# Eight transformer layers on eight cores: both parts of every norm sum, one product for the squares, new hand-written orders

## The chip, the cores and the metric

The kernel runs on the 8 cores of one Trainium2 chip. Every core runs the same program on its own tokens and nothing passes between cores. The metric is the device time of the slowest core, in microseconds. Over three runs the kernel before took 628.71, 630.19 and 665.82 us (median 630.19).

## The reference, cut to what matters

The input is 2 sequences of 1024 tokens with 128 features. After a layer norm, `xn`, two branches are computed and joined:

```
for i in range(8):                                   # the attention stack
    Q = elu(x @ Wq + bq) + 1;  Kf = elu(x @ Wk + bk) + 1;  V = x @ Wv + bv
    KV = sum over tokens of Kf * V;   sumK = sum over tokens of Kf
    att = Q * KV / (Q * sumK + 1e-6)                 # elementwise, 1024 wide
    y = gelu(att @ Wo + bo)
    x = layer_norm(y + x) * s1 + b1'
    h = gelu(gelu(x @ W1 + b1) @ W2 + b2)
    x = layer_norm(h + x) * s2 + b2'
g = silu(mixture of 32 experts (4 chosen per token) and one shared expert, of xn)
out = input + x * g
```

## The kernel before

Features lie on the 128 partitions and tokens along the free axis. A core holds all 1024 tokens of one sequence, since the sums over tokens need them, in two halves of 512 called a and b; its own 256 tokens come first. In the last layer (LAST, number 7) only the own 256 tokens are carried from the query on, while keys and values still cover all 1024.

A layer has two parts. In the middle part there are 8 blocks j of 128 columns for each half and for each of q, k and v (fills like `q:3_a`); each fill is three TensorE products (high times high, low times high, high times low, lines 502 to 504), since weights and state are split in two parts of the type float32r. ScalarE takes exp of q and k (`exp_q`, `exp_k`), then ln and exp again of the query (`ln_q`, `inv_q`); VectorE finishes the feature maps (`phi_k`, `cut_q`, `phi_q`) and the product with v (`kv`). Then the `out` products follow, eight for a half, in float32 (line 543).

The part between is a chain for each half: `gelu_y` (ScalarE), `sum1` (VectorE), `centre1` (TensorE, subtracts the mean by a product with a matrix), `square1` (ScalarE), `var1` (TensorE, averages the squares by a product), `ln_var1` and `rstd1` (ScalarE), `norm1`, `mid_hi` and `mid_lo` (VectorE), four `up` fills, four `hidden` on ScalarE, four `down`, `gelu_down`, and then the same norm again with a 2 in each name (`sum2` to `norm2`), `state_hi` and `state_lo`, after which the next layer's first q or k fill can start. GELU and exp/ln need different activation tables, so ScalarE loads a table (line 652) at each change.

A float32 product is split for half b alone: `SPLIT_SUMS` and `SPLIT_SQUARES` are both [(0, 1), (1, 1)], pairs of norm and half. A split means two more operations on VectorE, `upper` (a cast, line 1074) and `lower` (a subtraction, line 1078), or `sq_upper` and `sq_lower` for the squares (lines 1083, 1087), and then two float32r products (lines 556 and 557, 568 and 569) in place of one float32 product (line 560, 572), which shows as two records in the profile.

The order of all work on each engine is written by hand in strings: `PE_ORDERS`, `ACT_ORDERS`, `DVE_ORDERS`, `POOL_ORDERS`, one string for layer 0, one (the cycle) for layers 1 to 6, one for the last. A step with "-" belongs to the layer before. An engine works strictly in that order and waits on semaphores. `BANK_STEPS` gives each product its PSUM bank; `wait_bank` makes a fill wait until the last one in its bank has been read.

Beside the layers run the experts (`pair_up`, `pair_tanh`, `pair_sigmoid`, `pair_silu`, `pair_product`, `pair_weigh`: three of 17 pairs in a layer from layer 1), and the routing, 35 small VectorE operations, two for each `route` step. GpSimd scales the next layer's raw weights (`scale_k`, `scale_q`, line 768), and makes their low parts (`split_q`, `split_k`, `split_v`, line 773; `split_up`, line 781) once VectorE has cast the high parts (`upper_q`, `upper_k`, `upper_v`, `upper_up`). `wsum` adds up the scaled output weights. SyncE issues the loads.

Of the kernel before, what the change touches and what calls it, by code (L numbers as in the profile page):

```python
# [43 lines left out]
def recurrent_attention_gated_by_experts(nc: bass.Bass, t: dict, out: bass.AP):  # L44
# [14 lines left out]
    with ExitStack() as c:  # L59
# [119 lines left out]
        SPLIT_SUMS, SPLIT_SQUARES = [(0, 1), (1, 1)], [(0, 1), (1, 1)]  # L179
        ROUTE_PARTS, ROUTE_LAYERS, ROUTE_AT_ONCE = 9, 2, 2  # L180
        ROUTING_STEPS = 28 + OB + EXPERTS.bit_length() - 1

# [3 lines left out]
            first_centre_a first_centre_b first_average_a first_average_b q:0_a k:0_a q:1_a k:1_a k:2_a v:0_a k:3_a  # L186
            q:2_a v:1_a v:2_a q:3_a k:4_a k:5_a k:6_a v:3_a k:7_a v:4_a v:5_a k:0_b k:1_b q:4_a q:5_a k:2_b k:3_b
            v:6_a k:4_b v:7_a q:6_a k:5_b v:0_b v:1_b q:7_a k:6_b v:2_b v:3_b k:7_b q:0_b q:1_b v:4_b v:5_b v:6_b
            q:2_b q:3_b v:7_b q:4_b q:5_b q:6_b out:0_a gate_logits out:1_a q:7_b out:2_a out:3_a out:4_a out:5_a
            out:6_a out:7_a const out:0_b out:1_b out:2_b centre1_a out:3_b var1_a out:4_b out:5_b out:6_b out:7_b  # L190
            up:0_a up:1_a up:2_a centre1_b up:3_a var1_b down:0_a down:1_a down:2_a down:3_a up:0_b up:1_b
        """, """
            up:2_b- up:3_b- centre2_a- down:0_b- var2_a- down:1_b- down:2_b- down:3_b- pair_up:0 turn_weights- k:0_a
            k:1_a v:0_a q:0_a centre2_b- q:1_a k:2_a k:3_a k:4_a var2_b- q:2_a v:1_a q:3_a k:5_a v:2_a q:4_a k:6_a
            k:7_a v:3_a k:0_b v:4_a v:5_a k:1_b k:2_b v:6_a q:5_a k:3_b v:7_a k:4_b q:6_a v:0_b k:5_b k:6_b v:1_b
# [5 lines left out]
            up:2_b- up:3_b- centre2_a- down:0_b- down:1_b- down:2_b- var2_a- down:3_b- experts_out:0 experts_out:1  # L201
            q:0_a k:0_a v:0_a k:1_a centre2_b- experts_out:2 k:2_a q:1_a k:3_a q:2_a var2_b- experts_out:3 v:1_a
            q:3_a k:4_a experts_out:4 k:5_a v:2_a experts_out:5 v:3_a experts_out:6 experts_out:7 v:4_a turn_weights-
            k:6_a k:7_a v:5_a q:4_a k:0_b k:1_b v:6_a k:2_b v:7_a k:3_b k:4_b k:5_b q:5_a v:0_b q:6_a v:1_b k:6_b
            k:7_b v:2_b v:3_b q:7_a v:4_b v:5_b v:6_b v:7_b out:0_a out:1_a out:2_a out:3_a out:4_a out:5_a out:6_a
            out:7_a const centre1_a var1_a up:0_a up:1_a up:2_a up:3_a down:0_a down:1_a down:2_a down:3_a centre2_a
            var2_a
        """)
        ACT_ORDERS = ("""
            upper_first:0 first_square_a first_ln_a first_rstd_a first_square_b upper_first:2 upper_first:1  # L210
            first_ln_b first_rstd_b exp_q:0_a exp_k:0_a exp_q:1_a exp_k:1_a exp_k:2_a upper_first:3 exp_q:2_a
            exp_k:3_a exp_k:4_a exp_k:5_a exp_k:6_a exp_k:7_a exp_q:3_a exp_k:0_b exp_k:1_b exp_q:4_a exp_k:2_b
            exp_k:3_b exp_q:5_a exp_k:4_b exp_q:6_a ln_q:0_a exp_k:5_b ln_q:1_a inv_q:0_a ln_q:2_a exp_k:6_b
            inv_q:1_a inv_q:2_a exp_q:7_a exp_k:7_b ln_q:3_a exp_q:0_b exp_q:1_b ln_q:4_a inv_q:3_a ln_q:5_a
            inv_q:4_a exp_q:2_b ln_q:6_a inv_q:5_a exp_q:3_b ln_q:7_a inv_q:6_a exp_q:4_b inv_q:7_a exp_q:5_b
            ln_q:0_b exp_q:6_b ln_q:1_b inv_q:0_b exp_q:7_b ln_q:2_b inv_q:1_b inv_q:2_b ln_q:3_b ln_q:4_b inv_q:3_b
            prob gelu_y_a ln_q:5_b inv_q:4_b square1_a ln_q:6_b inv_q:5_b inv_q:6_b ln_var1_a ln_q:7_b rstd1_a
            inv_q:7_b gelu_y_b hidden:0_a hidden:1_a hidden:2_a square1_b hidden:3_a ln_var1_b rstd1_b gelu_down_a
            hidden:0_b
        """, """  # L220
            hidden:1_b- hidden:2_b- hidden:3_b- square2_a- ln_var2_a- rstd2_a- gelu_down_b- pair_tanh:0 exp_k:0_a
# [51 lines left out]
            cut_q:7_a phi_q:7_a bias_y sum1_a norm1_a mid_hi_a mid_lo_a sum2_a scale_gate finish  # L273
# [924 lines left out]
```

## Time and profile before

| what | us |
|---|---|
| three runs | 628.71, 630.19, 665.82 |
| the profiled execution, device time | 628.75 |
| its span, slowest core | 626.4 |
| spans of the eight cores | 625.2 to 626.4 |
| busy: TensorE, VectorE, ScalarE, GpSimd | 561.1, 501.7, 479.2, 113.9 |

The profiled execution took 628.75 us, 2.35 us more than its span. All cores are alike, with mean granted TensorE clocks of 0.963 to 0.979. The records of matmuls overlap, since they are pipelined, so the spacing of their starts is what a product costs. TensorE is busy for 90% of the span, but no engine is busy all the time: in the middle of a layer TensorE, and near its end ScalarE, are full, and between layers all wait for one another in turn.

### The profile page before, as it was taken

Reading aid. Unit: us, or ns where it says so; the run is one execution under the profiler, and the core shown is the slowest. Engines: PE = TensorE matmul, PEld = TensorE weight load, DVE = VectorE, ACT = ScalarE, POOL = GpSimd, SP = SyncE. Lnnn points to the kernel's source line nnn. Section 1 sums busy time; section 2 is a strip of 40 time slices with the busy share of each in tenths; the row PEclk is TensorE's granted clock in tenths of the full one; section 3 lists DMA queues with packets and bytes.
Section 4 is the critical chain, followed back from the end, with each engine's and each line's share of the span. In section 5 each row is a group of like instructions: output and inputs, shape, how many; then the busy total and the mean of one; then the engine's idle time right before and its main releaser. Section 6 shows DMA issues by size and latency. Waiting matters only on the chain. (4 is left out here: it accounts for less than half of the span.)

```text
span 626.4 us, 7196 instructions; the slowest of 8 cores (625.2 to 626.4 us)
## 1 busy us (share of the span) xinstructions
PE 561.1 (90%) x1922; PEld 360.7 (58%) x1922; DVE 501.7 (80%) x1227; ACT 479.2 (77%) x749; POOL 113.9 (18%) x116
## 2 busy tenths in 40 slices
PE   3899887998899997999889997999979999799964
PEld 1676446763557745676446763577635776367843
DVE  1999588996799966799678996599965999648962
ACT  3579984698586986869868797787977879667664
POOL 0311040004400043100440013400134001341010
PEclk9799997999899998999999999899998999989987
DMA  7250002000005003300023000320003200300000
GB/s 212 91 182 33 0 20 98 2 1 0 1 20 177 1 8 79 107 2 0 9 75 110 2 1 8 93 93 2 1 8 103 83 2 1 127 4 17 2 0 8
DMA packets 15463, 27.89 MB, mean 45 GB/s; under 512 B 2176, under 2 KB 4672, under 8 KB 15168
## 3 DMA queue, kind: packets, MB, share of 16 engines
q1 hardware_dynamic: 14704, 26.52, 13.8%
q10 hardware_dynamic: 720, 0.93, 0.5%
q8 instruction: 15, 0.25, 0.2%
q14 instruction: 24, 0.20, 0.1%
HBM read 27.27 MB, written 0.16 MB: 44 GB/s over the span
## 5 line engine op out<-in xcount | busy, mean ns | idle before, releaser
L660 ACT ACTIVATE phi_k<-bank,bias_k_exp 128x512 int32<-128x512 f32 x128 | 86.7, 688 | 46.2 <-PE bank L504 44.2
L543 PE MATMUL bank<-query,wo_scaled 128*128 128x512 f32 (+1 forms) x240 | 106.1, 582 | 2.6 <-DVE part_kv L889 1.6
L880 DVE SCALAR_TENSOR_TENSOR phi_k<-bank,bias_k,phi_k 128x512 f32<-128x512 f32 x128 | 93.2, 744 | 1.9 <-ACT phi_k L660 1.7
L669 ACT ACTIVATE query<-bank,table_f 128x512 f32<-128x512 f32 (+1 forms) x120 | 79.9, 673 | 14.7 <-PE bank L504 14.3
L889 DVE CUSTOM_DVE_ANT_0 phi_k<-phi_k,bank 128x512 f32<-128x512 f32 x128 | 85.4, 682 | 0.5 <-PE bank L504 0.5
L674 ACT ACTIVATE query<-query,slope 128x512 f32<-128x512 f32 (+1 forms) x120 | 82.3, 707 | 3.9 <-DVE query L898 2.4
L898 DVE SCALAR_TENSOR_TENSOR query<-bank,bias_q,query 128x512 f32<-128x512 f32 (+1 forms) x120 | 84.9, 726 | 0.5
L543 PEld LDWEIGHTS bank<-query,wo_scaled 128*128 128x128 f32 x240 | 44.6, 190 | 46.3 <-issue 35.4
L678 ACT ACTIVATE query<-query 128x512 f32<-128x512 f32 (+1 forms) x120 | 69.9, 615 | 0.3
L789 POOL TENSOR_TENSOR wo_scaled_sum<-wo_scaled 128x512 f32<-128x512 f32 x8 | 11.0, 1373 | 316.1 <-DVE wo_scaled L932 316.1
L652 ACT ACT_TABLE_LOAD x51 | 65.4, 1283 | 0.9
L502 PE MATMUL bank<-state_h,wk_h 128*128 128x512 f32 x128 | 53.4, 417 | 6.9 <-DVE state_l L1118 6.2
L502 PE MATMUL bank<-state_h,wq_h 128*128 128x512 f32 (+1 forms) x120 | 54.8, 457 | 4.7 <-DVE state_l L965 2.5
L894 DVE TENSOR_SCALAR query<-query 128x512 int32<-128x512 f32 (+1 forms) x120 | 55.0, 467 | 0.6 <-ACT query L669 0.6
L589 PE MATMUL bank<-hidden,ff 128*128 128x512 f32 (+1 forms) x120 | 54.1, 585 | 0.0
L502 PE MATMUL bank<-state_h,wv_h 128*128 128x512 f32 x128 | 52.2, 408 | 2.0 <-DVE part_kv L889 1.6
L503 PE MATMUL bank<-state_h,wk_l 128*128 128x512 f32 x128 | 51.4, 401 | 0.0
L504 PE MATMUL bank<-state_l,wk_h 128*128 128x512 f32 x128 | 51.3, 400 | 0.0
L504 PE MATMUL bank<-state_l,wv_h 128*128 128x512 f32 x128 | 50.9, 397 | 0.0
L503 PE MATMUL bank<-state_h,wv_l 128*128 128x512 f32 x128 | 50.8, 397 | 0.0
L503 PE MATMUL bank<-state_h,wq_l 128*128 128x512 f32 (+1 forms) x120 | 47.2, 393 | 0.0
L504 PE MATMUL bank<-state_l,wq_h 128*128 128x512 f32 (+1 forms) x120 | 47.1, 392 | 0.0
(165 smaller groups left out, 993.8 us busy)
## 6 DMA issues: line engine op xcount, KB each, us to landing
raw_v<-in_wqkv SPq DMA_DIRECT2D x16, 256.0 KB, 3.1
wo<-in_wo SPq DMA_DIRECT2D x16, 256.0 KB, 6.0
raw_k<-in_wqkv SPq DMA_DIRECT2D x15, 256.0 KB, 2.9
raw_q<-in_wqkv SPq DMA_DIRECT2D x14, 256.0 KB, 3.8
...
```

The source lines that it names most:

```text
L502: pe.matmul(o, w_h[m][g][:, cols], state_h[:, at], start=True, stop=False)
L503: pe.matmul(o, w_l[m][g][:, cols], state_h[:, at], start=False, stop=False)
L504: pe.matmul(o, w_h[m][g][:, cols], state_l[:, at], start=False, stop=True).then_inc(ready, 1)
L543: pe.matmul(bank_of(kind, 0, h)[:, 0:n], wg[:, b, :], query[u % RING_Q][:, 0:n], start=(b == 0), stop=(b == CB - 1)).then_inc(out_done[h], 1)
L652: sc.preload_act_table_set(table)
L660: sc.activation(phi_k[u % RING_K][:, :].bitcast(I32), bank_of("k", b, h)[:, :], ACT.Exp, scale=1.0 / K_STEPS, bias=bias_ke[:, layer, b:b + ...
L669: sc.activation(query[u % RING_Q][:, 0:n], bank_of("q", b, h)[:, 0:n], ACT.Exp, scale=1.0 / Q_STEPS, bias=table_f[:, layer, 0, b:b + 1]).t ...
L674: sc.activation(query[u % RING_Q][:, 0:n], query[u % RING_Q][:, 0:n], ACT.Ln, bias=1.0, scale=slope[:, b:b + 1]).then_inc(ln_q_done, 1)
L678: sc.activation(query[u % RING_Q][:, 0:n], query[u % RING_Q][:, 0:n], ACT.Exp, scale=-1.0)\
L880: v.scalar_tensor_tensor(out=place[:, :], in0=bank_of("k", b, h)[:, :], scalar=bias_k1[:, layer, b:b + 1], in1=place[:, :].bitcast(I32), o ...
L889: v.tensor_tensor_reduce(place[:, :], place[:, :], bank_of("v", b, h)[:, :], 1.0, 0.0, ALU.mult, ALU.add, part_kv[:, h, b:b + 1]).then_inc ...
L898: v.scalar_tensor_tensor(out=place, in0=bank_of("q", b, h)[:, 0:n], scalar=bias_q1[:, layer, b:b + 1], in1=place.bitcast(I32), op0=ALU.add ...
```

## The change

It does these things:

1. `SPLIT_SUMS` holds both halves of both norms; `SPLIT_SQUARES` is empty. In the last layer no sum is split.
2. In the last layer `up` is one float32 product of the unsplit weights with the state, in place of three; `mid_hi` writes to a part of `state`, and `mid_lo`, `upper_up` and `split_up` of that layer are gone.
3. All orders are new, and there is one more string: layer 6 has its own, and its end stands in the string of the last layer.
4. New banks.
5. A GpSimd memset of a `zeros` tile (128x512) is added at the start; nothing reads it. Step kinds no order uses any more are taken out of the code.

The core of the diff (of the orders, the cycle's around the norms):

```diff
-        SPLIT_SUMS, SPLIT_SQUARES = [(0, 1), (1, 1)], [(0, 1), (1, 1)]
+        SPLIT_SUMS, SPLIT_SQUARES = [(0, 0), (0, 1), (1, 0), (1, 1)], []
...
 PE_ORDERS, cycle
-            up:2_b- up:3_b- centre2_a- down:0_b- var2_a- down:1_b- down:2_b- down:3_b- pair_up:0 turn_weights- k:0_a
-            k:1_a v:0_a q:0_a centre2_b- q:1_a k:2_a k:3_a k:4_a var2_b- q:2_a v:1_a q:3_a k:5_a v:2_a q:4_a k:6_a
...
-            out:5_b out:6_b out:7_b centre1_a pair_up:1 var1_a centre1_b pair_up:2 var1_b up:0_a up:1_a up:2_a up:3_a
-            down:0_a down:1_a down:2_a down:3_a up:0_b up:1_b
+            up:1_b- up:2_b- up:3_b- centre2_a- turn_weights- down:0_b- var2_a- down:1_b- down:2_b- down:3_b- q:0_a
+            k:0_a q:1_a k:1_a centre2_b- q:2_a v:0_a k:2_a var2_b- v:1_a k:3_a k:4_a k:5_a v:2_a q:3_a v:3_a k:6_a
...
+            out:5_b out:6_b out:7_b centre1_a pair_up:0 var1_a centre1_b pair_up:1 var1_b pair_up:2 up:0_a up:1_a
+            up:2_a up:3_a down:0_a down:1_a down:2_a down:3_a up:0_b
 ACT_ORDERS, cycle
-            hidden:1_b- hidden:2_b- hidden:3_b- square2_a- ln_var2_a- rstd2_a- gelu_down_b- pair_tanh:0 exp_k:0_a
...
-            inv_q:5_b inv_q:6_b ln_q:7_b inv_q:7_b gelu_y_a gelu_y_b square1_a ln_var1_a square1_b rstd1_a ln_var1_b
-            rstd1_b hidden:0_a pair_tanh:1 hidden:1_a hidden:2_a hidden:3_a gelu_down_a pair_tanh:2 hidden:0_b
+            hidden:1_b- hidden:2_b- hidden:3_b- square2_a- ln_var2_a- rstd2_a- gelu_down_b- exp_q:0_a exp_k:0_a
...
+            ln_q:6_b ln_q:7_b inv_q:6_b inv_q:7_b gelu_y_a gelu_y_b square1_a ln_var1_a rstd1_a square1_b ln_var1_b
+            rstd1_b hidden:0_a pair_tanh:0 hidden:1_a hidden:2_a pair_tanh:1 hidden:3_a pair_tanh:2 gelu_down_a
+            hidden:0_b
 DVE_ORDERS, cycle
-            route:3- route:4- route:5- pair_silu:2- pair_product:2- route:6- route:7- route:8- norm2_a- state_hi_a-
...
-            cut_q:7_b phi_q:7_b sum1_a upper_up sum1_b upper1_b lower1_b upper_v:0 upper_q:0 sq_upper1_b norm1_a
-            sq_lower1_b mid_hi_a mid_lo_a norm1_b pair_weigh:1 route:0 upper_q:1 upper_k:0 route:1 pair_sigmoid:1
-            mid_hi_b route:2 pair_weigh:2 mid_lo_b upper_v:1 pair_silu:1 pair_product:1 pair_sigmoid:2 sum2_a
-            upper_k:1
+            sum2_a- upper2_a- lower2_a- pair_silu:2- route:8- pair_product:0- route:0 pair_product:1- weight_columns-
+            upper_v:1- pair_product:2- upper_q:0- norm2_a- state_hi_a- state_lo_a- sum2_b- upper2_b- lower2_b-
...
+            scale_wo:1 phi_q:5_b cut_q:6_b cut_q:7_b phi_q:6_b phi_q:7_b upper_up route:1 bias_y upper_q:1 sum1_a
+            upper1_a lower1_a route:2 route:3 sum1_b upper1_b upper_v:0 lower1_b upper_k:0 norm1_a mid_hi_a mid_lo_a
+            upper_k:1 pair_weigh:0 norm1_b mid_hi_b pair_weigh:1 route:4 route:5 pair_sigmoid:0 mid_lo_b pair_silu:0
+            pair_sigmoid:1 pair_sigmoid:2 pair_silu:1 route:6 route:7 pair_weigh:2
 DVE_ORDERS, layer 0, end
+            sum1_a upper1_a lower1_a sum1_b upper1_b lower1_b route:0 route:1 route:2 norm1_a mid_hi_a mid_lo_a
+            route:3 upper_k:1 halve_biases route:4 upper_q:1 route:5 norm1_b upper_k:0 mid_hi_b route:6 upper_v:0
+            route:7 mid_lo_b
 POOL_ORDERS, cycle
-            split_v:1- split_q:0- split_k:0- split_q:1- split_k:1- split_v:0- wsum split_up scale_k:0 scale_k:1
-            scale_q:1 scale_q:0
+            scale_k:1- scale_q:0- split_k:1- split_q:1- split_k:0- split_v:0- split_v:1- split_q:0- wsum scale_k:0
+            scale_q:1 split_up
 PE_ORDERS, last, from the middle of layer 6's norms
+            down:0_a- down:1_a- down:2_a- down:3_a- up:0_b- up:1_b- up:2_b- down:0_b- centre2_a- up:3_b- down:1_b-
+            var2_a- experts_out:0 down:2_b- experts_out:1 down:3_b- k:0_a q:0_a k:1_a k:2_a experts_out:2 centre2_b-
...
-                    if (k, h) in SPLIT_SUMS:
+                    if (k, h) in SPLIT_SUMS and layer < LAST:
...
+                    if layer == LAST:
+                        if b == 0:
+                            pe.wait_ge(up_in, 16 * LAYERS)
+                            pe.wait_ge(mid_upper[h], LAYERS)
+                        wait_bank(pe, fill)
+                        pe.matmul(o, up[:, cols], state[:, N:N + OWN], start=True, stop=True).then_inc(up_ready[h], 1)
+                        continue
```

## Rows read from the trace of the kernel before

**Rows 1.** Windows between first gelu_y of successive layers: us, busy by engine, clock, DMA

```profile
228.57:306.26 77.69, 72.56 (x248) 46.26 (x247) 64.07 (x154) 62.23 (x98) 15.00 (x14) 0.98 0.13 40
383.96:460.30 76.34, 71.25 (x248) 44.87 (x247) 65.12 (x154) 62.03 (x97) 15.58 (x14) 1.00 0.14 40
```

**Rows 2.** TensorE in time: first fill of layers 0, 1, 3, 5 and 7, with idle before

```profile
20.05 0.80 PE L502 MATMUL bank<-state_h,wq_h 128*128 128x512 f32 x1 [3.82 <-DVE state_l L965]
97.53 0.80 PE L502 MATMUL bank<-state_h,wk_h 128*128 128x512 f32 x1 [5.10 <-DVE state_l L1118]
256.37 0.50 PE L502 MATMUL bank<-state_h,wk_h 128*128 128x512 f32 x1
410.40 0.50 PE L502 MATMUL bank<-state_h,wk_h 128*128 128x512 f32 x1
567.17 0.47 PE L502 MATMUL bank<-state_h,wq_h 128*128 128x256 f32 x1
```

**Rows 3.** TensorE in time, between the parts of layer 4: start, us, operation, idle before

```profile
379.54 5.31 PE L543 MATMUL bank<-query,wo_scaled 128*128 128x512 f32 x12
385.58 1.10 PE L560 MATMUL bank<-y,centre 128*128 128x512 f32 x2 [0.72 <-DVE y L1063]
389.00 0.47 PE L556 MATMUL bank<-part_h,centre 128*128 128x512 f32 x1 [0.44 <-DVE part_l L1078]
392.86 0.47 PE L568 MATMUL bank<-part_h,average 128*128 128x512 f32 x1 [2.30 <-DVE part_l L1087]
393.99 0.47 PE L581 MATMUL bank<-part_h,up_h 128*128 128x512 f32 x1 [0.43 <-issue]
397.00 3.26 PE L589 MATMUL bank<-hidden,ff 128*128 128x512 f32 x7
```

**Rows 4.** The same engine, `up` of half a in layer 2

```profile
238.61 0.77 PE L581 MATMUL bank<-part_h,up_h 128*128 128x512 f32 x1 [0.43 <-issue]
243.04 1.45 PE L589 MATMUL bank<-hidden,ff 128*128 128x512 f32 x3
```

**Rows 5.** ScalarE in time, layer 4

```profile
383.96 0.69 ACT L719 ACTIVATE y<-bank,bias_y 128x512 f32<-128x512 f32 x1
386.71 0.60 ACT L733 ACTIVATE y<-bank 128x512 f32<-128x512 f32 x1 [1.07 <-PE bank L560]
389.73 0.60 ACT L733 ACTIVATE y<-bank 128x512 f32<-128x512 f32 x1 [0.51 <-PE bank L557]
393.59 0.60 ACT L738 ACTIVATE y<-bank 128x512 f32<-128x512 f32 x1 [2.75 <-PE bank L569]
394.88 1.28 ACT L652 ACT_TABLE_LOAD   x1
405.09 0.60 ACT L733 ACTIVATE y<-bank 128x512 f32<-128x512 f32 x1 [0.87 <-PE bank L560]
```

**Rows 6.** Waits in total over the span: engine, line, for whom, us, times, longest

```profile
PE bank L568 <- DVE part_l L1087: 15.9, 7, 3.2
```

**Rows 7.** VectorE in time, layer 4

```profile
386.46 1.37 DVE L1074 CAST part_h<-y 128x512 fp32r<-128x512 f32 x1
391.03 0.42 DVE L1083 CAST part_h<-y 128x512 fp32r<-128x512 f32 x1
392.03 0.68 DVE L1087 TENSOR_TENSOR part_l<-y,part_h 128x512 fp32r<-128x512 f32 x1
402.03 1.78 DVE L1069 SCALAR_TENSOR_TENSOR y<-mid,table_g,y 128x512 f32<-128x512 f32 x1
```

**Rows 8.** GpSimd in time in layer 4, then GpSimd and VectorE in layer 0

```profile
387.52 1.80 POOL L768 TENSOR_SCALAR raw_k<-raw_k 128x512 f32<-128x512 f32 x2
86.55 1.27 POOL L773 TENSOR_TENSOR wv_l<-raw_v,wv_h 128x512 fp32r<-128x512 f32 x1 [25.03 <-DVE wv_h L1128]
86.59 1.26 DVE L822 TENSOR_TENSOR lo<-lo 128x16 f32<-128x16 f32 x1
```

**Rows 9.** TensorE in time, tail of the last layer, 256 columns

```profile
613.58 0.55 PE L581 MATMUL bank<-part_h,up_h 128*128 128x256 f32 x1 [2.39 <-issue]
```

More of the change, by code:

```diff
@@ L176, in recurrent_attention_gated_by_experts @@
         block = c.enter_context(nc.Block())
-        SPLIT_SUMS, SPLIT_SQUARES = [(0, 1), (1, 1)], [(0, 1), (1, 1)]
+        SPLIT_SUMS, SPLIT_SQUARES = [(0, 0), (0, 1), (1, 0), (1, 1)], []
         ROUTE_PARTS, ROUTE_LAYERS, ROUTE_AT_ONCE = 9, 2, 2
         ROUTING_STEPS = 28 + OB + EXPERTS.bit_length() - 1
+        WARM_PASSES = 3
         PE_ORDERS = ("""
[L186 to L191, printed above, removed]
@@ L200, in recurrent_attention_gated_by_experts @@
-        """, """
[L201 to L207, printed above, removed]
+            first_centre_a first_average_a first_centre_b first_average_b k:0_a gate_logits q:0_a v:0_a k:1_a q:1_a
@@ L208, in recurrent_attention_gated_by_experts @@
         """)
         ACT_ORDERS = ("""
[L210 to L218, printed above, removed]
+            upper_first:2 upper_first:1 upper_first:0 first_square_a upper_first:3 first_ln_a first_rstd_a
@@ L245, in recurrent_attention_gated_by_experts @@
-            phi_q:5_a kv:2_b phi_k:6_b phi_k:7_b cut_q:7_a sums:1 phi_q:6_a cut_q:0_b phi_q:7_a kv:3_b phi_q:0_b
-            kv:4_b kv:5_b mean:0 kv:6_b scale_wo:0 cut_q:1_b kv:7_b cut_q:2_b phi_q:1_b mean:1 cut_q:3_b scale_wo:1
-            cut_q:4_b phi_q:2_b phi_q:3_b logits phi_q:4_b cut_q:5_b phi_q:5_b halve_biases route:0 bias_y sum1_a
-            cut_q:6_b cut_q:7_b phi_q:6_b phi_q:7_b norm1_a mid_hi_a mid_lo_a sum1_b upper1_b lower1_b sq_upper1_b
-            sq_lower1_b norm1_b mid_hi_b mid_lo_b upper_q:1 route:1 upper_k:0 sum2_a upper_v:0 upper_q:0 route:2
@@ L265, in recurrent_attention_gated_by_experts @@
[L265 to L273 removed]
+            centre tables split_first:2 split_first:3 upper_up split_first:0 split_first:1 first_norm_a first_hi_a
@@ new lines, in recurrent_attention_gated_by_experts @@
+        """, """
+            upper_q:0- pair_weigh:0- upper_v:0- pair_weigh:1- upper_q:1- mid_hi_b- mid_lo_b- pair_sigmoid:0- route:4-
+            sum2_a- upper2_a- lower2_a- pair_silu:0- pair_sigmoid:1- pair_weigh:2- upper_v:1- pair_product:0-
+            pair_silu:1- pair_product:1- pair_silu:2- upper_k:0- norm2_a- state_hi_a- state_lo_a- sum2_b- upper2_b-
+            lower2_b- pair_weigh:0 phi_k:0_a phi_k:1_a kv:0_a upper_k:1- cut_q:0_a phi_q:0_a phi_k:2_a kv:1_a
+            norm2_b- cut_q:1_a phi_k:3_a phi_k:4_a route:1- kv:2_a phi_q:1_a state_hi_b- route:7- cut_q:2_a phi_k:5_a
+            state_lo_b- kv:3_a phi_q:2_a phi_k:6_a kv:4_a cut_q:3_a phi_k:7_a phi_k:0_b kv:5_a phi_k:1_b phi_q:3_a
+            gate route:2- phi_k:2_b kv:6_a phi_k:3_b cut_q:4_a sums:0 phi_q:4_a kv:7_a kv:0_b phi_k:4_b kv:1_b
+            phi_k:5_b phi_k:6_b kv:2_b phi_k:7_b kv:3_b cut_q:5_a mean:0 kv:4_b sums:1 kv:5_b kv:6_b scale_wo:0
+            kv:7_b phi_q:5_a mean:1 cut_q:6_a scale_wo:1 cut_q:7_a phi_q:6_a phi_q:7_a bias_y sum1_a norm1_a mid_hi_a
+            sum2_a scale_gate finish
```

182 lines of the change are left out of this document (98 added, 84 removed), and 16 rows, old and new, of the table BANK_STEPS.

## The prediction, made before the changed kernel was run

> **What bounds the kernel now.** I read the windows from one layer's first `gelu_y` to the next first. The reader is to see that layer 2 takes 77.69 us and layer 4, with the same work, 76.34, and that the mean clock is the one figure that sets them apart [rows 1]. Then TensorE in time: the next layer begins with its first fill at 256.37 after `gelu_y_a` at 228.57 (27.8 us later), and at 410.40 after 383.96 (26.4 later) [rows 1, 2]. From the first fill to the next `gelu_y_a` it is 306.26 - 256.37 = 49.9 us. So a layer is a middle part of 49.9 us and a chain of 26.4 or 27.8.
>
> The middle part is TensorE's. An `out` product costs 2 x 5.31/12 = 0.885 us [rows 3], a fill of three float32r products at most 0.75 (12 products of `up` in 3.01 us from 393.99 to 397.00, [rows 3]). 48 fills and 16 `out` are at most 36.0 + 14.2 = 50.2 us: nothing is left to win there unless the few remaining waits close.
>
> The chain is where engines wait. In layer 4 TensorE waits 2.30 us at 392.86 for the split squares of half b, and 15.9 us over seven layers [rows 3, 6]; ScalarE waits 2.75 us for the same thing before `ln_var1_b` at 393.59, and the GELU table that `hidden:0_a` needs can only be loaded after `rstd1_b`, at 394.88 [rows 5]. So half b's squares hold up half a. In layer 2 the twelve `up` products after that wait take 243.04 - 238.61 = 4.43 us against 3.01 in layer 4 [rows 3, 4]: a clock at its lower level, 1.2 GHz, for part of them. That is the 1.4 us between the two kinds of layer.
>
> **The chain after the change, in layer 4's times.** T is `gelu_y_a`'s start.
>
> *Splitting the sum of half a.* New on VectorE: cast 0.42 and subtraction 0.68 [rows 7], with the hand-over after `sum1_a` 1.2 us in all. From product to square it is 386.71 - 385.58 = 1.13 us for float32 and 389.73 - 389.00 = 0.73 for the split form [rows 3, 5]: 0.40 back. `square1_a` moves from T+2.75 to T+3.55. The cast before took 1.37 us where GpSimd scaled weights (387.52) and 0.42 where it did not [rows 7, 8]. The new GpSimd order puts `scale_k:0`, `scale_q:1` behind `wsum`, in the middle part, and `upper_up` now stands before `bias_y`, so `split_up` and the other two scalings run from about T-3 to T+0.2; then GpSimd waits for `upper_k:1`. I take the clean durations; the other end is +1.25 us.
>
> The Trainium skill, SBUF — State Buffer, section "SBUF: two separate sides", says that VectorE and GpSimd share a port pair as an exclusive lock, so whoever comes second is blocked for the whole instruction. The trace agrees at 386.46 and 86.59 [rows 7, 8]. By it four more SBUF-only operations per layer would speak against the change, at up to 1.3 us each.
>
> *One product for the squares of half b.* ScalarE: `square1_a` 0.6, table 1.28, ln 0.6: `rstd1_a` ends at T+6.7. `square1_b` follows, once `centre1_b` is there (its parts are ready at about T+5.0). `var1_b` in float32 takes 1.13 from start to `ln_var1_b`, which comes at T+8.5, against 393.59 - 383.96 = T+9.63 before [rows 5]. `hidden:0_a`, a table load later, starts at T+11.1 against T+12.2. Work of TensorE: per layer two sums change to the cheap form and two squares to the dear one, +/-0.4 each, net nothing.
>
> *From hidden to centre2.* All three `pair_tanh` (0.4 each) now stand here, two before `hidden:3_a`, which ends at T+14.3 (before T+15.0); the last `down` of half a and so `gelu_down_a` come at T+15.5 (before T+16.8). `sum2_a` took 1.78 us at 402.03 [rows 7], which I put down to GpSimd's splits, as in layer 0 [rows 8]. In the new order four splits run from about T+9.3 to T+14.5, which holds up `mid_hi_b`, `pair_weigh` and `pair_sigmoid` by 1.25 us each; VectorE is through at T+16.85, so 0.65 us is lost. Then sum, cast and subtraction: `centre2_a` at T+18.95, `square2_a` at T+19.7, against 405.09 = T+21.1 [rows 5]. From there to the first fill it was 5.3 us and stays so, since `pair_product` and `upper_v` end before `norm2_a`. The first fill comes at T+25.0, where it was T+26.4 or T+27.8: 1.4 us in layer 4 and, if the clock holds, 2.8 in layers 2, 3 and 5.
>
> **The clock** is the largest uncertain term. Layer 4 kept 2.4 GHz through the same pattern in which layer 2 fell to 1.2 [rows 1, 3, 4]. Now TensorE's wait of 2.3 us becomes about 1.0 with a `pair_up` on either side, against a gap before `centre1_a` that grows from 0.7 to about 1.9. I take it that the clock holds. The Trainium skill, TensorE: Matmul & The Clock Gate, section "What's actually happening", says that the default state is throttled and that activity releases it, and that the moment varies from run to run. By that, too, closing the long wait favours the high level without securing it in each layer.
>
> **The middle part.** In it the split squares of b go from VectorE (-1.1 us, not its bound) and `var2_b` costs TensorE 0.4 more, `centre2_a` and `centre2_b` none: +0.3 per layer. The new orders and banks can't be read off the trace. Nothing before shows more than a microsecond to win in a layer; a bank that comes free late costs as much. I take 0, with +/-1 us a layer as its bounds.
>
> **Layers 0 and 1** carry the routing. In layer 0 before, TensorE waited 5.1 us for layer 1's first fill at 97.53 [rows 2], as small VectorE operations took 1.26 us each beside splits [rows 8]. After, `route:3` to `route:7` stand between `mid_lo_a` and `mid_lo_b`, again beside splits: `norm1_b` comes at T+14.5, and its bank holds `down:0_a`, which would be ready at T+11.8; `mid_lo_b` at T+20 delays `up:0_b`. The chain is about 28.3 us. The middle part begins about 0.7 later, as `split_first:1` is ahead of `first_norm_a` (the two `upper_first` ahead of `first_square_a` are covered by the wait for `up`), and lasts about 49.3, as it has no norm in it. `out` of both halves is now interleaved, which before kept half b eight products behind. Layer 0's first fill was at 20.05 [rows 2]: 20.05 + 0.7 + 49.3 + 28.3 = 98.3, where layer 1's was 97.5: +0.8. Layer 1: 158.84 - 77.7 = 81.1 us before, from 97.53 to 256.37 [rows 2]. After: middle part 51.3 (a low clock at its start), chain 25.0 + 2.1 for four `route` steps ahead of `sum2_a`: 78.4, so -2.7.
>
> **Layers 6 and 7.** Layer 6 took 567.17 - 410.40 - 77.7 = 79.1 us, so its chain 29.2 [rows 2]. After: 25.0, and `experts_out:0` and `:1` ahead of the first fill, about 0.9 beyond what they fill: 25.9, so -3.3. From 567.17 to the end it is 59.2 us; less split squares, `upper_up` and a clear GpSimd give -1.5. In the tail, `up` on 256 columns ran at the low clock, twelve products in 2.70 us from 613.58 [rows 9]. Four float32 products have four times the columns of one such product: 3.6 us at the same level against 2.7, or half that if the clock has risen, less 0.5 for `mid_lo`. I take +0.3, bounds -0.8 and +0.6.
>
> **The sum.** +0.8 - 2.7 - 3 x 2.8 - 1.4 - 3.3 - 1.5 + 0.3 = -16.2; +0.3 of the middle part in layers 1 to 6 is +1.8: -14.4. The profiled execution took 628.75 us, 2.35 more than its span of 626.4, and is one of the two close runs (628.71, 630.19); the median is 630.19. 628.75 - 14.4 gives 614 us.
>
> **The rivals.**
>
> 1. *The clock falls all the same.* For it: the same pattern gave both levels, and the gap before `centre1_a` grows. Against it: the longest wait is halved. 1.4 us back in layers 2, 3 and 5, in 1 and 6 as much: 614 + 7 = 621.
> 2. *The middle part takes the gain.* VectorE is busy 64 of 77.7 us [rows 1]; if a bank or a `phi_q` comes late, TensorE waits. At +1 to +1.5 us in each of seven layers it is 621 to 625.
> 3. *Slower: VectorE becomes the bound of the chain.* If GpSimd's scalings do not end by T but lie on the cast and subtraction of half a in both norms, each of four operations costs 1.25 more, 5 us a layer, less the 2.8 of before: +2.2 for seven layers, 15 us, beside losing the 14 of the sum: 628.75 + 15 = 644. It decides from about 2 us per layer on. Against it: GpSimd has 15 us of work in 77.7 [rows 1] and its order keeps clear of them.
> 4. *Better than read*: the waits left in the middle part close too, 1 us a layer: 607.
>
> **How the numbers follow.** My forecast with its spread (607 to 618) has 0.50, rival 4 0.12, rival 1 0.17, rival 2 0.16, rival 3 0.05. The range reaches from 604 to 627, leaving out rival 3 and the ends of 4 and 2. Two per cent, about what a measurement of this kernel can tell from no change, lies at 617.6 below the median: rival 4, nine tenths of the forecast and a small part of rival 1 are faster, 0.58; slower by over 2% is part of rival 3, 0.04; the rest is 0.38.
>
> **What would show it.** `ln_var1_b` at T+8.5 and `hidden:0_a` at T+11.1; TensorE's wait ahead of `var1_b` near 1 us, not 2.3; casts after `sum1_a` and `sum2_a` at 0.42; first fills at T+25; twelve `up` in 3.0 us in every layer; layers of 75 us; layer 1's first fill still near 98. I am wrong if these casts last over 1 us, if the clock falls in most layers, or if first fill to `gelu_y_a` lasts over 51 us.

## The result, and the profile after

The changed kernel takes 606.78 us (median of four runs, the lowest 603.2, the profiled one 607.18), the kernel before 629.55 beside it: ratio 0.9624, 95% interval 0.9566 to 0.9681. The prediction was 614 (604 to 627). In one of the four, 618.86 us, the cores of one die ran at a lower clock than in the others, and every ratio here leaves such runs out. The profiled execution had a span of 604.5 us. Its page:

```profile
span 604.5 us, 7184 instructions; the slowest of 8 cores (596.5 to 604.5 us)
PE 553.5 (92%) x1918; PEld 355.1 (59%) x1918; DVE 507.4 (84%) x1225; ACT 475.9 (79%) x747; POOL 109.0 (18%) x116
DVE 41%; PE 28%; ACT 15%; issue 10%; DMA 4%; SPq 1%; DVEq 0%; ACTq 0%
```

The last row is the chain that ended last, by engine. Two things stand out: two cores (4 and 7) are 4 to 8 us behind the others, and DMA loads hold 4% of the chain, half of it the load `w<-in_w`. That load also holds back the two cores, as shown below.

The windows of layers 2 and 4, the columns as in [rows 1]:

```profile
221.36:294.55 73.19, 70.78 (x247) 44.94 (x246) 66.64 (x154) 62.41 (x98) 14.37 (x14) 1.00 0.14 42
367.74:440.95 73.21, 70.79 (x247) 44.96 (x246) 66.66 (x154) 62.43 (x97) 13.62 (x13) 1.00 0.14 42
```

Both layers now take 73.2 us at a granted clock of 1.00, where they took 77.69 and 76.34. TensorE's busy time per layer fell by 0.5 to 1.8 us, VectorE's rose by 1.5 to 2.6.

TensorE in time: the first fills of layers 1, 2, 3, 5 and 7 (as [rows 2]), and in between the sums, squares and `up` of layer 4 (as [rows 3]):

```profile
99.05 0.50 PE L539 MATMUL bank<-state_h,wq_h 128*128 128x512 f32 x1 [0.90 <-DVE state_l L1133]
173.25 0.50 PE L539 MATMUL bank<-state_h,wq_h 128*128 128x512 f32 x1 [0.87 <-DVE state_l L1133]
246.45 0.50 PE L539 MATMUL bank<-state_h,wq_h 128*128 128x512 f32 x1 [0.90 <-DVE state_l L1133]
370.55 0.47 PE L593 MATMUL bank<-part_h,centre 128*128 128x512 f32 x1 [0.44 <-DVE part_l L1097]
375.08 1.10 PE L609 MATMUL bank<-y,average 128*128 128x512 f32 x2 [0.29 <-ACT y L777]
376.69 0.59 PE L625 MATMUL bank<-part_h,up_h 128*128 128x512 f32 x1
379.69 3.63 PE L633 MATMUL bank<-hidden,ff 128*128 128x512 f32 x8
386.78 0.47 PE L593 MATMUL bank<-part_h,centre 128*128 128x512 f32 x1 [0.39 <-DVE part_l L1097]
392.84 0.50 PE L539 MATMUL bank<-state_h,wq_h 128*128 128x512 f32 x1 [0.90 <-DVE state_l L1133]
545.74 0.80 PE L539 MATMUL bank<-state_h,wk_h 128*128 128x512 f32 x1
```

ScalarE in the same layer (as [rows 5]); T, the start of `gelu_y_a`, is 367.74:

```profile
367.74 0.69 ACT L763 ACTIVATE y<-bank,bias_y 128x512 f32<-128x512 f32 x1
370.21 0.69 ACT L763 ACTIVATE y<-bank,bias_y 128x512 f32<-128x512 f32 x1 [1.78 <-PE bank L580]
371.29 0.60 ACT L777 ACTIVATE y<-bank 128x512 f32<-128x512 f32 x1 [0.39 <-PE bank L594]
376.22 0.60 ACT L782 ACTIVATE y<-bank 128x512 f32<-128x512 f32 x1 [1.28 <-PE bank L609]
378.79 0.69 ACT L768 ACTIVATE hidden<-bank,table_g 128x512 f32<-128x512 f32 x1
383.36 0.69 ACT L772 ACTIVATE y<-bank,table_g 128x512 f32<-128x512 f32 x1 [1.05 <-PE bank L633]
387.53 0.60 ACT L777 ACTIVATE y<-bank 128x512 f32<-128x512 f32 x1 [0.41 <-PE bank L594]
```

The wait of 2.30 us ahead of half b's squares is 0.29 (about 1.0 was forecast), and twelve products of `up` take 3.00 us (376.69 to 379.69) at 2.4 GHz. The second row is new in kind: `gelu_y_b` waits 1.78 us for TensorE's last `out`. For the same reason TensorE idles only 0.44 us ahead of `centre1_a`, where a gap of about 1.9 was forecast: it is still at the `out` products while VectorE casts and subtracts. VectorE's casts of half a's sums, in norm 1 and norm 2, and a cast of half b beside a split on GpSimd:

```profile
369.25 0.43 DVE L1093 CAST part_h<-y 128x512 fp32r<-128x512 f32 x1
378.30 1.61 DVE L1118 TENSOR_SCALAR part_h<-mid,table_g 128x512 fp32r<-128x512 f32 x1
385.48 0.43 DVE L1093 CAST part_h<-y 128x512 fp32r<-128x512 f32 x1
```

**The ledger.** By core 4's first fills, the last column adds up to 604.5 - 626.4 = -21.9:

| part | predicted | measured |
|---|---|---|
| to layer 1's first fill | +0.8 | 99.05 - 97.53 = +1.5 |
| layer 1 | -2.4 | 74.20 - 80.91 = -6.7 |
| layers 2, 3, 5 | -2.5 each | -4.7, -4.5, -5.1 |
| layer 4 | -1.1 | -3.1 |
| layer 6 | -3.0 | 80.31 - 79.07 = +1.2 |
| layer 7 with its tail | -1.2 | 58.8 - 59.2 = -0.5 |

(The predicted ones hold the +0.3 of the middle part.) The ordinary layers gave 2 us more than forecast, and layer 6 gave nothing on this core. On core 0, which does not wait for the load below, layer 6 takes 74.4 us, 4.7 less than before.

**Layer 6.** SyncE's issues and TensorE on core 4:

```profile
524.32 0.51 SPq L470 DMA_DIRECT2D spread<-expert_weights  x1
524.88 0.47 SPq L498 DMA_DIRECT2D w<-in_w  x1
```

```profile
538.58 1.19 PE L660 MATMUL bank<-cw_t,b 32*128 32x256 f32 x2 [2.87 <-DMA w<-in_w]
539.70 1.22 PE L661 MATMUL bank<-expert_hidden,w 128*128 128x256 f32 x2
```

SyncE's order has the last `spread` load ahead of `w2`, the experts' second weights. That load waits for a `pair_weigh` which the new VectorE order puts after `gelu_y_a`, so `w2` is issued 11.8 us after it (524.88 - 513.11); before it was 3.6 (541.61 - 538.00). The 1088 KB land 13.5 us later on this core, after TensorE has come to `experts_out:0`; before, they were there 15 us ahead of it (issue at 541.61, landing 7.4 us later, first use at 564.48). TensorE waits 2.87 us here, 2.78 on core 7, 0.64 on core 1 and not at all on core 0, and on core 4 the next products run at 1.2 GHz.

### The profile page after: what moved, and what is told of

It is laid out like the page before. It is cut to its first block, busy times and chain, and to the rows that moved or that the text cites. A ratio compares the mean times of both kernels' runs of the same rounds, so it can differ in the third digit from the quotient of the medians.

```text
span 604.5 us, 7184 instructions; the slowest of 8 cores (596.5 to 604.5 us)
## 1 busy us (share of the span) xinstructions
PE 553.5 (92%) x1918; PEld 355.1 (59%) x1918; DVE 507.4 (84%) x1225; ACT 475.9 (79%) x747; POOL 109.0 (18%) x116
## 4 chain that ended last, share of the span: by engine, by line
DVE 41%; PE 28%; ACT 15%; issue 10%; DMA 4%; SPq 1%; DVEq 0%; ACTq 0%
DVE phi_k L903 8%; DVE query L921 7%; DVE phi_k L912 6%; PE bank L539 5%; DVE query L917 4%; PE bank L541 4%; PE bank L540 4%; PE bank L580 4%; ACT L696 3%; PE bank L609 2%; DMA w<-in_w 2%; PE bank L633 2%; ACT y L787 2%; ACT y L782 2%; ACT query L718 2%
## 5 line engine op out<-in xcount | busy, mean ns | idle before, releaser
L580 PE MATMUL bank<-query,wo_scaled 128*128 128x512 f32 (+1 forms) x240 | 104.3, 584 | 1.3 <-DVE part_kv L912 0.8
L718 ACT ACTIVATE query<-query,slope 128x512 f32<-128x512 f32 (+1 forms) x120 | 79.9, 711 | 2.0 <-DVE query L921 2.0
L696 ACT ACT_TABLE_LOAD x49 | 62.9, 1283 | 0.9
L633 PE MATMUL bank<-hidden,ff 128*128 128x512 f32 (+1 forms) x120 | 55.8, 597 | 1.5 <-DVE mid L1107 1.5
L539 PE MATMUL bank<-state_h,wq_h 128*128 128x512 f32 (+1 forms) x120 | 50.0, 417 | 6.4 <-DVE state_l L1133 4.5
L541 PE MATMUL bank<-state_l,wk_h 128*128 128x512 f32 x128 | 51.1, 399 | 0.0
L541 PE MATMUL bank<-state_l,wv_h 128*128 128x512 f32 x128 | 50.8, 397 | 0.0
```

The lines of the kernel that those rows point to most:

```text
L539: pe.matmul(o, w_h[m][g][:, cols], state_h[:, at], start=True, stop=False)
L541: pe.matmul(o, w_h[m][g][:, cols], state_l[:, at], start=False, stop=True).then_inc(ready, 1)
L580: pe.matmul(bank_of(kind, 0, h)[:, 0:n], wg[:, b, :], query[u % RING_Q][:, 0:n], start=(b == 0), stop=(b == CB - 1)).then_inc(out_done[h], 1)
L696: sc.preload_act_table_set(table)
L718: sc.activation(query[u % RING_Q][:, 0:n], query[u % RING_Q][:, 0:n], ACT.Ln, bias=1.0, scale=slope[:, b:b + 1]).then_inc(ln_q_done, 1)
```

## The experiments

My theory after the result had three parts: that the late `w2` cost some 5 us, that the splits made the chain, and that the rest of the gain came from the middle part. One table serves all: layer 3 or 4 on core 4, in us.

| kernel | first fill to `gelu_y_a` | first fill to last `out` | `gelu_y_a` to first fill | layer |
|---|---|---|---|---|
| before | 49.9 | 50.8 | 26.4 or 27.8 | 76.3 or 77.7 |
| old orders, squares in one (e10) | 50.1 | 51.0 | 25.6 | 75.7 |
| old orders, both (e3) | 50.1 | 51.0 | 27.6 or 29.1 | 77.7 or 79.2 |
| new orders, old splits (e2) | 49.2 | 51.6 | 25.5 | 74.7 |
| new orders, squares in one (e9) | 48.1 | 50.5 | 24.6 | 72.7 |
| new orders, both: the change (also e1) | 48.1 | 50.5 | 25.1 | 73.2 |

### w2's load early

```
             layer LAST-1, ahead of the last load_spread on SyncE:
+                sp.wait_ge(pair_up, PAIRS + 1)
+                sp.dma_start(w2, t["w2"]).then_inc(w2_in, 16)
             layer LAST: the same two lines taken out
```

> The changed kernel, with one edit on SyncE: the load of the experts' second weights (w2) is issued before the last spread load instead of behind it. In the changed kernel the slowest core waits 2.87 us for w2 ahead of the first expert product, since the load is issued at gelu_y_a + 11.8 us, behind a spread load that waits for a pair_weigh which the new order has moved; on cores 4 and 7 it takes 13.5 us and TensorE's clock falls in the wait. Theory (a wait for a DMA that the new order has made late): issued about 5 us earlier, no core waits for it, layer 6's chain falls from 32.6 us to about 27 on the slowest core, the cores draw together near 597, and the time is 601 us. Rival (the load is slow because all cores read at once, wherever it stands): 607 us as the changed kernel.

Measured (e1): 601.92 us, ratio 0.9549 (0.9534 to 0.9564), all cores' spans within 596.7 and 599.6.

```profile
520.19 0.33 SPq L513 DMA_DIRECT2D w<-in_w  x1
```

```profile
535.77 0.69 PE L659 MATMUL bank<-cw_t,b 32*128 32x256 f32 x2
539.97 0.79 PE L538 MATMUL bank<-state_h,wk_h 128*128 128x512 f32 x1
```

No wait is left on any core; the load lands 5.8 us after its issue on core 4, where it took 13.5, and layer 6's chain is 539.97 - 513.22 = 26.75 us instead of 32.6. So the late `w2` is what layer 6 lost. It is worth 4.9 us of the median, and 1 to 5 against the single runs of the changed kernel (603.2 to 607.18), in which the load was not equally late. Of the kernels below that start from the change, e5, e7, e8, e9, e11 and e12 have this repair; e2 has not.

### New orders with the old splits

```
-SPLIT_SUMS, SPLIT_SQUARES = [(0, 0), (0, 1), (1, 0), (1, 1)], []
+SPLIT_SUMS, SPLIT_SQUARES = [(0, 1), (1, 1)], [(0, 1), (1, 1)]
 (upper/lower of half a out of VectorE's orders; sq_upper/sq_lower of b behind norm1_a,
  and behind cut_q:2_a or phi_q:1_a; the late w2 as in the change)
```

> The changed kernel with the old splits: sums split for half b alone, squares of half b in two parts, in the new orders. Theory (the new orders carry the gain, the splits move work of equal size): square1_a 0.8 us earlier, ln_var1_b 0.4 us later at gelu_y_a + 8.9, centre2_a 0.7 earlier, a chain of 24.8 us where it is 25.1; VectorE has the same count of operations; 606 us, between 603 and 610. Rival (splitting all sums and no squares carries the gain): the wait ahead of var1_b is back at over 2 us and the low clock with it, 2.5 us a layer, 622 us.

Measured (e2): 620.06 us, ratio 0.9842 (0.9826 to 0.9858). My theory, that the orders bring nearly all and the splits little, missed. In an ordinary layer the chain is 0.4 longer than the change's, the middle part 1.1 us:

```profile
404.87 0.47 PE L605 MATMUL bank<-part_h,average 128*128 128x512 f32 x1 [1.37 <-DVE part_l L1106]
```

This is TensorE's only wait in the middle part beside the one at its first fill: for half b's split squares. Layers 1 to 5 make up 7.5 us of the 13.3 between the two kernels. Most of the rest is in layer 7, whose middle part takes 44.3 to 45.5 us instead of 39.6, with a wait of up to 3.23 us for the same squares at the place that I gave them there; so part of the 13.3 is that place and not the split.

### The old orders with the new splits, and with one of them

```
 before.py, orders as they were
-SPLIT_SUMS, SPLIT_SQUARES = [(0, 1), (1, 1)], [(0, 1), (1, 1)]
+e3:  [(0, 0), (0, 1), (1, 0), (1, 1)], []    (upper/lower of a right behind each sum)
+e10: [(0, 1), (1, 1)], []                    (sq_upper/sq_lower taken out, nothing else)
```

> The kernel before with the change of the splits alone: sums of both halves split (cast and subtraction right behind the sum), squares in one product, old orders otherwise. Theory (as above): hidden:0_a about 1 us earlier, the second norm's cast and subtraction beside GpSimd's splits 1.5 us later, the low clock gone in some layers: 625 us, between 620 and 631. Rival (the splits carry the gain): 612 us or less.

> The kernel before (630 us) with one part of the change alone: half b's squares in one float32 product, no cast and no subtraction of squares; the sums of half a unsplit, orders and banks as before. Theory: TensorE's wait of 2.3 us before var1_b falls to about 1, ln_var1_b comes at about T+8.3 instead of T+9.6, and the clock holds in each layer, so that the chain is 25 us and the time 616 to 620. What made both splits together slower (637.3) was then the splitting of half a. Rival: in the orders of before the next operation on VectorE or the table loads take that place, and the time is 625 to 630.

Measured (e3 and e10): both parts 637.32 us, ratio 1.0117 (1.0099 to 1.0135), slower than before; squares alone 620.90, ratio 0.9854 (0.9839 to 0.987), just above the 616 to 620 of its theory. So one half of the change gives 9 us in the old orders, and the other costs 16. TensorE with both splits, in layer 4:

```profile
392.04 0.47 PE L556 MATMUL bank<-part_h,centre 128*128 128x512 f32 x1 [1.91 <-DVE part_l L1078]
410.79 0.47 PE L556 MATMUL bank<-part_h,centre 128*128 128x512 f32 x1 [1.87 <-DVE part_l L1078]
413.01 1.89 PE L572 MATMUL bank<-y,average 128*128 128x512 f32 x2
```

and VectorE there:

```profile
392.93 1.38 DVE L1074 CAST part_h<-y 128x512 fp32r<-128x512 f32 x1
407.67 1.78 DVE L1069 SCALAR_TENSOR_TENSOR y<-mid,table_g,y 128x512 f32<-128x512 f32 x1
```

Half a's split makes TensorE wait 1.9 us twice, once in each norm, and behind the second wait the squares take 1.89 us instead of 1.10: the low clock. With the squares alone, ScalarE:

```profile
386.38 0.60 ACT L738 ACTIVATE y<-bank 128x512 f32<-128x512 f32 x1 [0.76 <-PE bank L572]
```

`ln_var1_b` comes at T+7.65 (386.38 - 378.73), before T+9.63, and layers 2 to 5 take 75.7 to 75.9 us each: the clock holds in all.

### GpSimd's place, in the old orders

```
 e3, and in VectorE's order of the cycle
-... cut_q:7_b phi_q:7_b sum1_a upper1_a lower1_a upper_up sum1_b
+scale_wo:1 upper_up cut_q:4_b ... cut_q:7_b phi_q:7_b sum1_a upper1_a lower1_a sum1_b
```

> The orders of before with the new splits (637.3 us), and the cast of the next up weights moved ahead by some 5 us, so that GpSimd's split of them and its scalings are through before the sums. Theory: what made the new splits slower than the kernel before were operations of VectorE that lay beside GpSimd's (casts of 1.4 and 1.0 us, a sum of 1.8); with the first of these places clear the casts after the first sums take 0.43 us, the chain of layer 4 shortens by 1 to 2 us, and the time is about 628 (625 to 632). Rival: the splits themselves fill VectorE and the place of GpSimd's work is no matter: 635 to 639.

Measured (e6): 640.94 us, ratio 1.0169 (1.0154 to 1.0184). The theory missed. VectorE:

```profile
379.79 1.49 DVE L894 TENSOR_SCALAR query<-query 128x512 int32<-128x512 f32 x1
391.48 0.43 DVE L1074 CAST part_h<-y 128x512 fp32r<-128x512 f32 x1
```

The cast after the sum takes 0.43 us, as wanted. But GpSimd's work (from 379.62 on) now lies beside the last `cut_q` operations, one of which takes 1.49 us where others take 0.42, and `gelu_y_a` comes 51.1 us after the first fill instead of 50.1. The price was moved, not saved. The Trainium skill, SBUF — State Buffer, section "SBUF: two separate sides", calls the port pair of the two engines an exclusive lock; the trace agrees with it at the new place too (1.49 against 0.42).

### Half a's sums unsplit, in the new orders

```
 e1, and
-SPLIT_SUMS = [(0, 0), (0, 1), (1, 0), (1, 1)]
+SPLIT_SUMS = [(0, 1), (1, 1)]        (upper1_a lower1_a upper2_a lower2_a taken out)
```

> The changed kernel with w2's load early (601.9 us), with half a's sums in one float32 product again, both norms (no cast and no subtraction after sum1_a and sum2_a); all else, squares in one product too, as in the changed kernel. Theory: splitting half a costs the chain 0.8 us at each norm (cast and subtraction 1.2 against 0.4 won on the product), and the rest of the change pays: square1_a at T+2.75 instead of T+3.55, first fill at about T+23.8 instead of T+25.1, and the time 594 to 597 us. Rival: the product's two more passes and the order around it take that back, or the clock falls: 600 us or more.

Measured (e9): 600.30 us, ratio 0.9525 (0.9511 to 0.9539), against 0.9549 with the split: better than the change's form by about 1.5 us, at the edge of the two intervals, and not by the 5 to 8 that I expected. The trace says why, T = 364.42:

```profile
366.64 1.02 PE L596 MATMUL bank<-y,centre 128*128 128x512 f32 x2
```

```profile
367.69 0.60 ACT L776 ACTIVATE y<-bank 128x512 f32<-128x512 f32 x1
```

The sum is there at 365.89, yet the product starts at 366.64, without a wait: TensorE is still at the last `out` products of half b. So `square1_a` comes at T+3.27, not T+2.75, and the split (T+3.55) costs 0.3 us there and 0.5 us over the whole chain.

### Work that nobody needs, in the middle part

```
 e1, layers 1 to 6
+e5:  cast and subtraction, 128x512, on VectorE ahead of kv:0_a
+e7:  ACT.Exp of 128x512 on ScalarE behind gelu_down_b
+e11: ACT.Square of 128x512 at the same place
```

> The changed kernel with w2's load early (601.9 us), and in the middle part of layers 1 to 6, ahead of the first kv product on VectorE, two operations that nobody needs: a cast and a subtraction of 128x512 into a tile of their own, the size of the two split-square operations that the change took out (0.43 and 0.69 us). Theory: with the new orders VectorE paces the middle part, so first fill to gelu_y_a grows from 48.1 to about 49.2 us in each of the six layers, the chain stays at 25.1, and the time is about 608.5 us (607 to 610). Rival, my prediction's reading that the middle part is TensorE's: the 1.1 us lie beside products, the middle stays 48.1 and the time 602.

> The changed kernel with w2's load early (601.9 us), and in layers 1 to 6 one exponential of 128x512 into a tile of its own between gelu_down_b and the first exp of the next layer: about 0.6 us of ScalarE at the place where the kernel before had pair_tanh:0. Theory: a part of the 1.8 us that the middle part lost came from ScalarE's earlier start, so first fill to gelu_y_a grows by 0.3 to 0.6 us per layer and the time to 604 to 605.5. Rival: ScalarE has slack there, and the time stays at 602.

> As the exponential of 0.63 us that cost 2.0 us per layer, but a square, which brings no table load with it (the exponential came with one of 1.28 us). If each us that ScalarE starts its exps later costs the middle part as much, 0.6 us more per layer in layers 2 to 7: 605.5 us. If part of it has slack (1.91 us of work gave 2.0): 602 to 604.

Measured (e5, e7, e11): 607.57 us (0.9644, 0.9629 to 0.9658), 613.56 (0.9737, 0.9721 to 0.9753), 604.36 (0.9593, 0.9579 to 0.9608). Against 601.92 that is +5.7, +11.6 and +2.4. The middle part grows to 49.2, 50.1 and 48.6 us. TensorE's waits in it, one row from each kernel in this order:

```profile
404.57 0.50 PE L539 MATMUL bank<-state_h,wv_h 128*128 128x512 f32 x1 [1.02 <-DVE part_kv L918]
```

```profile
401.87 0.50 PE L539 MATMUL bank<-state_h,wq_h 128*128 128x512 f32 x1 [1.57 <-DVE query L924]
```

```profile
398.12 0.50 PE L539 MATMUL bank<-state_h,wq_h 128*128 128x512 f32 x1 [0.15 <-DVE query L924]
```

In the kernel without them TensorE has no wait from the first fill (392.96) to `centre1_a` (443.87). 1.12 us of VectorE cost 1.1, 0.6 of ScalarE 0.5. The exponential cost 2.0 because it brought a table load:

```profile
395.94 0.69 ACT L772 ACTIVATE y<-bank,table_g 128x512 f32<-128x512 f32 x1
396.64 1.28 ACT L776 ACT_TABLE_LOAD   x1
397.94 0.63 ACT L776 ACTIVATE dead<-zeros 128x512 f32<-128x512 f32 x1
398.59 1.28 ACT L696 ACT_TABLE_LOAD   x1
```

0.63 + 1.28 = 1.91 us of work. Its theory had forgotten the load. The Trainium skill, ScalarE: Activation LUTs, section "What ACT_TABLE_LOAD costs", puts a switch at 1283 ns and a drain of some 1380 on top; the rows show 1.28 and no gap after it (396.64 + 1.28 = 397.92, next start 397.94), and the measurement decides: 1.3 us.

With the new orders, then, the start of the middle part has no slack on either engine. With the old orders it has: taking the same two VectorE operations out (e10) left it at 50.1.

### The clock alone

```
 before.py, in front of the split squares of half b, norm 1
+    for _ in range(6):
+        pe.matmul(o, average[:, :], state_h[:, at], start=True, stop=True)
```

> The kernel before with six more float32r products of 512 columns put into TensorE's wait ahead of var1_b (their result is overwritten by var1_b), 1.4 us of the 2.3 us of that wait, at no cost on the chain. Theory (that wait is what lets the clock fall, and the low clock costs 1.4 us in layers 1, 2, 3, 5 and 6): the twelve up products take 3.0 us in every layer and the time is 622 us. Rival (the clock is not governed by that wait, or its fall costs nothing): 629 us.

Measured (e4): 623.34 us, ratio 0.9894 (0.9878 to 0.991). TensorE in layer 2, where twelve `up` took 4.43 us [rows 4]:

```profile
236.44 1.74 PE L568 MATMUL bank<-state_h,average 128*128 128x512 f32 x6
239.00 0.50 PE L571 MATMUL bank<-part_h,average 128*128 128x512 f32 x1 [0.83 <-DVE part_l L1090]
240.23 0.47 PE L584 MATMUL bank<-part_h,up_h 128*128 128x512 f32 x1 [0.49 <-issue]
243.18 3.69 PE L592 MATMUL bank<-hidden,ff 128*128 128x512 f32 x8
```

Six products that compute nothing fill the wait, twelve `up` take 2.95 us, and layers 3 to 5 take 76.3 us each; before, only layer 4 did on this core. So the clock is worth 7 us (630.36 - 623.34), and closing TensorE's gap buys it.

### The last layer's up in three products again

```
 e1, and the last layer's up as up_h*part_h + up_l*part_h + up_h*part_l, with mid_lo_a,
 upper_up and split_up back in the last layer's orders
```

> The changed kernel with w2's load early (601.9 us), and the last layer's up as three float32r products of 256 columns again instead of one float32 product: mid_lo_a, the cast and GpSimd's split of the last up weights are back. My prediction put the single product at +0.3 us on the tail (3.6 us at the low clock against 2.7, less 0.5 for mid_lo, part of it at the high one). Theory now, from the 3.75 us that the four products take on the slowest core: up 2.7 instead of 3.75, mid_lo +0.48, so the time from gelu_y_a to the end shrinks by about 0.5 us; time 601.4. Rival, that the split costs more than the product saves: the tail grows, 602.5 or more.

Measured (e8): 601.61 us, ratio 0.9549 (0.9533 to 0.9565), against 601.92: no difference.

```profile
585.02 0.55 PE L617 MATMUL bank<-part_h,up_h 128*128 128x256 f32 x1 [2.39 <-DVE part_l L1110]
```

```profile
584.98 3.55 PE L618 MATMUL bank<-state,up 128*128 128x256 f32 x8 [2.34 <-DVE state L1117]
```

The first row is this kernel (twelve products, `down` starting at 587.72), the second e1 (`down` at 588.37). The single product starts 0.58 us earlier after `gelu_y_a` (5.38 against 5.96), as it needs no `mid_lo`, and the four together last 0.69 us longer (3.39 against 2.70). From `gelu_y_a` to the end both take 18.1 us (597.2 - 579.06, 597.7 - 579.60). This part of the change is worth nothing either way.

### A version with repairs

```
 e9, layer 6 to 7
 VectorE -upper_q:0- pair_weigh:0- upper_v:0- pair_weigh:1- upper_q:1- mid_hi_b- mid_lo_b-
         +upper_q:0- mid_hi_b- mid_lo_b- pair_weigh:0- upper_v:0- pair_weigh:1- upper_q:1-
 TensorE -var2_a- experts_out:0 down:2_b- experts_out:1 down:3_b- k:0_a q:0_a k:1_a
         +var2_a- down:2_b- down:3_b- experts_out:0 k:0_a q:0_a experts_out:1 k:1_a
```

> The kernel with half a's sums unsplit (600.3 us) and two repairs in the hand-over from layer 6 to layer 7: mid_hi_b and mid_lo_b ahead of four casts and weighings on VectorE, which lay beside GpSimd's splits (1.5 and 1.6 us each), and the last two down products of half b ahead of the experts' first products on TensorE. Theory: up of half b starts 1 us earlier, the first fill of layer 7 comes 0.5 to 1.5 us earlier, and the time is 599.3 (598.5 to 600). Rival: the experts' products only move into a wait of the next layer's start, 600.3.

Measured (e12): 599.26 us for the profiled run; three others (620.95 to 662.19 us) are left out, so there is no interval, and a gain over 600.30 is not shown by the time. Layer 6's chain is 25.3 us instead of 26.9, the middle part behind it 40.2 instead of 39.6: 1 us of the 1.6 stays.

```profile
520.14 0.48 DVE L1117 TENSOR_SCALAR part_h<-mid,table_g 128x512 fp32r<-128x512 f32 x1
520.65 1.66 DVE L1121 SCALAR_TENSOR_TENSOR part_l<-mid,table_g,part_h 128x512 fp32r<-128x512 f32 x1
```

The second of the two operations still lies beside GpSimd, as it did in e9 (1.63 us); the first was clear of it there too (0.47). What the repair took out of their way are two weighings and two casts, of 1.51 and 1.49 us beside splits.

## Why the prediction came out where it did

**The chain of an ordinary layer came as forecast.** Forecast and measured in layer 4: `square1_a` T+3.55 and 3.55, `ln_var1_b` T+8.5 and 8.48, `hidden:0_a` T+11.1 and 11.05, `gelu_down_a` T+15.5 and 15.6, `square2_a` T+19.7 and 19.8, first fill T+25.0 and 25.1. The casts of half a took 0.43 us. One reading behind them was loose: the cast of 1.37 us at 386.46 lay beside GpSimd's `split_up` (385.85 to 387.56), not beside the scaling that starts at 387.52; what lies beside the scalings of before (a subtraction of 0.98 us, a cast of 0.83) is stretched less. The clock held in every ordinary layer, so rival 1 did not happen, and e4 shows that its price (1.4 us a layer) was right. The forecast weighed the shorter wait ahead of `var1_b` (1.0) against a longer gap ahead of `centre1_a` (1.9); the runs had 0.29 and 0.44, so that weighing was never put to the test.

**The middle part: the largest miss.** The step was "I take 0, with +/-1 us a layer as its bounds", resting on "nothing is left to win there". It measured -1.8 us (49.9 to 48.1). TensorE was full, as I read, and stayed so: first fill to last `out` went only from 50.8 to 50.5, and of waits there were 0.42 us to close. What I overlooked is that the middle part, as I had cut it, does not end with TensorE. It ends with `gelu_y_a` on ScalarE, which came 0.9 us ahead of the last `out` before and comes 2.4 ahead now; e2, e3 and e10 show that this lead belongs to the orders (2.4 with the new ones, 0.9 with the old, 0.1 with the old ones as e6 changed them). Layer 4's middle part before and after, the columns as in [rows 1]:

```profile
334.06:383.96 49.90, 49.20 (x181) 33.45 (x182) 46.12 (x123) 43.20 (x71) 2.71 (x3) 1.00 0.06 18
319.62:367.74 48.12, 47.85 (x177) 32.87 (x178) 45.49 (x119) 42.77 (x69) 6.36 (x8) 1.00 0.12 41
```

ScalarE is busy for 43.20 us and idle for 6.70 before, busy for 42.77 and idle for 5.35 after: 0.4 of the 1.8 us is work that left the stretch (mostly a `pair_tanh`), 1.4 is idle time. Of the idle time 5.8 and 4.6 us are waits for TensorE's fills; the last such wait ends 21.5 us after the first fill before and 17.9 after, and from there on ScalarE works with waits of 0.4 us at most until `gelu_y_a`. So the second half of the middle part is ScalarE's, and what counts is how early the fills feed it.

With the lead, sum, cast and subtraction of half a run beside `out` products, and the split for which I charged 0.8 us per norm costs 0.5 for both (e9). In the old orders there was no such cover (waits of 1.91 and 1.87 us in e3), and that split cost 16 us (e3 against e10), the low clock that came back in some layers included. The removed squares, which I costed as "not its bound", are worth 1.1 us a layer in the new orders (e2, and e5 by another way) and nothing in the old. Rival 4 named the place, with 1 us a layer from waits of TensorE; 1.8 came, mostly by another way, and that its time of 607 came out is luck, since the late load took 4.9 us back.

**Layer 6: the wrong sign.** The step was "25.0, and `experts_out:0` and `:1` ahead of the first fill, about 0.9 beyond what they fill: 25.9, so -3.3". It measured 32.6 on the slowest core. I had followed VectorE's order and not the loads queued behind its `pair_weigh` on SyncE: 4.9 us by e1. Without the wait (core 0, and e1) the chain is 26.75, 0.85 over the forecast.

**Layer 1:** -6.7 instead of -2.4. I kept "a low clock at its start" for its middle part. In the trace of before its first fill stood behind a wait of 5.10 us [rows 2]; now the wait is 0.90, each product takes 0.50 us or less, and the middle part is 48.1 us as elsewhere (51.3 forecast). The chain is 26.1 us (27.1 forecast). A short wait and so a held clock was my argument for the other layers; I did not apply it here.

**Layer 0:** its middle part takes 50.6 us (49.3 forecast) and its chain 27.1 (28.3 forecast); two misses of over 1 us cancel.

**Layer 7 and the tail:** -0.5 instead of -1.2; the single `up` product, +0.3 in the sum, is 0 by e8.

**The sum** was -14.4 and is -21.9 on this core. I forecast about 4 us too little gain in layer 1, 2 too little in each of layers 2 to 5, and 4 too much in layer 6. That leaves 614 where 606.78 was measured: inside the range by luck, because misses had opposite signs. Without the late load it would have been 602, outside it. The change is better than the forecast, and one DMA hid that.

**Orders and splits.** e10 and e9 have the same sums and squares split; with the old orders it is 620.90 us, with the new ones (and the early `w2`, worth up to 5 us, and the single last `up`) 600.30. Squares in one product alone gave 9 us, the new orders alone 10 (e2, with the late `w2`), both together, with the early `w2`, 30.

What stays open: which step of the new orders feeds ScalarE earlier was not taken apart; the orders of the four engines and the banks were always changed together.
